# Third pass of a four-layer graph network in the order of block size, with the dense work of each block inside the pass

### What is the reference?

```python
# ln(x): (x - mean) / sqrt(var + 1e-5) over the 96 features
h = relu(ln(x)); x = x + concat(h, segment_sum(h[src] * w, dst)) @ W0.T + b0        # pass 1
h = relu(ln(x)); a = h + segment_sum(relu(h[src] + edge_attr @ We + be), dst)       # pass 2
g = relu(a @ W1 + b1) @ W2 + b2; x = x + relu(batchnorm(g))
h = relu(ln(x)); m = relu(h[src]) + 1e-7                                            # pass 3
ex = exp(m - segment_max(m)[dst]); s = segment_sum(ex * m, dst) / segment_sum(ex, dst)
x = x + (h + s) @ W3 + b3
h = relu(ln(x)) @ W4; e = leaky_relu((h @ att_src)[src] + (h @ att_dst)[dst])       # pass 4
x = x + tanh(softmax-weighted segment_sum of h[src], with self loops, + bias4)
```

### What does the change do?

The blocks are sorted by how many tiles they have, on the chip, ahead of pass 1 (`step_order`, 13 exchanges between VectorE and TensorE). It yields the rows that pass 3 runs by: block, slot, tile and original number of each step, and a second list of source indices, which is gathered, turned and stored between passes 1 and 2. A tile shared by two blocks is still gathered once, and the neighbour's step is done with it. The rows of the old order are stored and loaded back for pass 4.

From iteration 11 on, each iteration of pass 3 also carries the work of one finished block, a job: division, product with W3, residual, normalisation (root by Ln and Exp and one correction step), product with W4, and the store of its table rows. Five jobs are left for after the pass. `dense(2)`, `dense(3)` and the chunked table store of pass 4 are gone; its gather waits for the 98 stores. The 128x98 rows `H3` of pass 4 become `H` and a small tile of scores.

```diff
+WAIT = 11
...
+        JOB = 3 * D + 2 * P + 16
+        TAILN = NB - (ITERS - WAIT)
...
+        def with_jobs(eng, stages, load, jobs):
+
+            top, earliest = max(s[0] for s in stages), min(s[0] for s in stages)
+
+            def issue(g, first, limit):
+                for lag, fn in stages:
+                    c = first - lag
+                    if 0 <= c < limit:
+                        if lag == earliest and load is not None and c % HALF == 0:
+                            load(g + c // RING, c % RING)
+                        fn(g + c // RING, c % RING)
+
+            def body(g, limit, depth):
+                for j in range(RING):
+                    issue(g, top + j, limit)
+                    for at, late, fn in jobs:
+                        if at == j and late <= depth:
+                            fn(g - late if isinstance(g, int) else g + (-late), None)
+
+            for i in range(top):
+                issue(0, i, STEPS)
+            with eng.Fori(0, WAIT) as g:
+                body(g, STEPS, -1)
+            body(WAIT, STEPS, 0)
+            with eng.Fori(WAIT + 1, ITERS - 1) as g:
+                body(g, STEPS, 1)
+            body(ITERS - 1, RING, 1)
+            for at, late, fn in jobs:
+                if late:
+                    fn(ITERS - 1, None)
+            for at, late, fn in jobs:
+                for i in range(TAILN):
+                    fn(ITERS + i, i)
...
             for L in range(4):
+                if L == 2:
+                    sp.wait_ge(added, 2 * (STEPS + 1))
+                    sp.wait_ge(s_rstored, 16 * 8)
+                    for i, t in enumerate((block_of_step, slot32_of_step, natural_of_step, t1_of_step, done_of_tile)):
+                        sp.dma_start(t, rows_dram[i:i + 1, :]).then_inc(s_rloaded, 16)
+                    sp.wait_ge(s_idx, 32)
+                if L == 3:
+                    sp.wait_ge(added, 3 * (STEPS + 1))
+                    for i, t in enumerate((block_of_step, t1_of_step, done_of_tile)):
+                        sp.dma_start(t, rows_dram[5 + i:6 + i, :]).then_inc(s_rloaded, 16)
                 for h in range(COLS // HALF):
-                    stage_indices(h, h * HALF)
+                    stage_indices(idx2_dram if L == 2 else idx_dram, h, h * HALF)
...
+                if L == 1:
+                    pool.wait_ge(order_v, 13)
+                    for c in range(SCH):
+                        pool.indirect_dma_start(psrc[:, c, :].bitcast(I32), None, src, bass.IndirectOffsetOnAxis(ap=ti[:, c:c + 1], axis=0))\
+                            .then_inc(s_er, 16)
                 if L == 2:
...
-                if L == 3:
-                    for c in range(CH):
-                        e, m = A2[:, cut(c), 0:D], A2[:, cut(c), D:2 * D]
-                        pool.wait_ge(dv_inv, (c + 1) * DU)
-                        pool.tensor_tensor(e, e, m, ALU.mult).then_inc(message, 1)
-                        pool.wait_ge(message, c + 1)
-                        pool.tensor_tensor(H[:, cut(c), :], H[:, cut(c), :], e, ALU.add).then_inc(dv_div, 1)
-                pool.wait_ge(tab_wr[L], 16 * CH)
+                pool.wait_ge(tab_wr[L], 16 * CH if L < 3 else 16 * NB + 16)
                 def body(g, count):
...
+                def turn(which, g, i):
+                    b = job_place(i)[which]
+                    pe.wait_ge(jv, of_job(JV, ("input", "normal")[which], g, i))
+                    pe.transpose(PS[0:D, job_bank(2 * which, i), 0:P], b, ident[:, :]).then_inc(jp, 1)
+
+                def project(which, g, i):
+                    t = job_place(i)[2 + which]
+                    pe.wait_ge(ja, of_job(JA, ("copy1", "relu2")[which], g, i))
+                    w = (w3, w4x)[which]
+                    pe.matmul(PS[:, job_bank(2 * which + 1, i), 0:(D, D + 3)[which]], t, w[:, :], start=True, stop=True).then_inc(jp, 1)
+                    with_jobs(pe, [(0, sum_tile)], None, [
+                        (7, 0, lambda g, i: turn(0, g, i)), (10, 0, lambda g, i: project(0, g, i)),
+                        (15, 0, lambda g, i: turn(1, g, i)), (1, 1, lambda g, i: project(1, g, i))])
 
...
+            def step_order():
+                wide = lambda r: r.rearrange("p (c e) -> p c e", c=4)
+                def bank(first, part):
+                    return PS[part, first:first + 4, 0:SW // 4]
+
+                def after(k):
+                    dve.wait_ge(order_p, k)
+
+                def ready(ins):
+                    link(ins)
+                    dve.nop(nofuse=True).then_inc(order_v, 1)
+
+                rows = slice(0, NB)
...
+                def own(i):
+                    link(dve.tensor_scalar(own_tiles[rows, :], count[rows, :], t_base[:, i:i + 1], None, ALU.is_ge))
+                    ready(dve.scalar_tensor_tensor(out=own_rows[rows, :], in0=count[rows, :], scalar=t_end[:, i:i + 1], in1=own_tiles[rows, :],
+                                                   op0=ALU.is_lt, op1=ALU.mult))
+
+                dve.wait_ge(s_io, 11)
+                own(0)
+                after(9)
+                link(dve.tensor_tensor(wide(tile_at), wide(count), bank(0, slice(0, P)), ALU.add))
+                link(dve.tensor_tensor(wide(scratch[0:1, :]), wide(tile_at[0:1, :]), bank(4, slice(0, 1)), ALU.subtract))
...
+            act.wait_ge(order_v, 13)
+            for i, r in enumerate((placed[0:1, :], placed[32:33, :], placed[64:65, :], placed[96:97, :], done_at[0:1, :])):
+                act.dma_start(rows_dram[i:i + 1, :], r).then_inc(s_rstored, 16)
...
+            def turned_copy(which, g, i):
+                t = job_place(i)[2 + which]
+                act.wait_ge(jp, of_job(JP, ("turn1", "turn2")[which], g, i))
+                act.activation(t[0:D, :], PS[0:D, job_bank(2 * which, i), 0:P], (ACT.Copy, ACT.Relu)[which]).then_inc(ja, 1)
+
+            def deviation_root(g, i):
+                cols = job_place(i)[5]
+                act.wait_ge(jv, of_job(JV, "centred", g, i))
+                act.activation(job_place(i)[0], job_place(i)[1], ACT.Square, accum_out=cols[:, 7:8]).then_inc(ja, 1)
+                act.wait_ge(ja, of_job(JA, "square", g, i))
+                act.activation(cols[:, 8:9], cols[:, 7:8], ACT.Ln, bias=col[:, 5:6], scale=1.0 / D).then_inc(ja, 1)
+                act.wait_ge(ja, of_job(JA, "log", g, i))
+                act.activation(cols[:, 8:9], cols[:, 8:9], ACT.Exp, scale=-0.5).then_inc(ja, 1)
+
+            def place_rows(g, i):
+                b = act.value_load(block_of_job[:, bass.DynSlice(g, 1)], min_val=0, max_val=NB - 1)
+                rows, ps = job_place(i)[4], PS[:, job_bank(3, i), :]
+                act.wait_ge(jp, of_job(JP, "product2", g, i))
+                if i is None:
+                    act.wait_ge(tab_wr[3], g * 16 + (16 - 16 * WAIT))
+                act.copy(rows, ps[:, 0:D + 3])
+                act.copy(H[:, bass.DynSlice(b, 1), :].rearrange("p a f -> p (a f)"), ps[:, 0:D])
+                act.copy(scores[:, bass.DynSlice(b, 1), :].rearrange("p a f -> p (a f)"), ps[:, D + 1:D + 3]).then_inc(ja, 1)
+                act.wait_ge(ja, of_job(JA, "placed", g, i))
+                act.dma_start(tab[3].rearrange("(b p) f -> b p f", p=P)[bass.DynSlice(b, 1), :, :].rearrange("a p f -> (a p) f"),
+                              rows[:, 0:D + 2]).then_inc(tab_wr[3], 16)
+
+            act.sem_inc(tab_wr[3], 16)
+            act.preload_act_table_set("natural_log_exp_and_others")
+            act.wait_ge(s_rloaded, 16 * 5)
+            with_jobs(act, [(0, follow_steps(2)), (0, exponent)], None, [
+                (10, 0, lambda g, i: turned_copy(0, g, i)), (14, 0, deviation_root), (2, 1, lambda g, i: turned_copy(1, g, i)), (4, 1, place_rows)])
 
             def follow_attention(g, k):
...
+            def load_by_size(g, k):
+                load_blocks_and_slots(g, k)
+                dve.load(nats[k:k + HALF], natural_of_step[:, bass.DynSlice(g * RING + k, HALF)])
+
-                    s = g * RING + k
+                    s = dve.snap(nats[k], min_val=0, max_val=STEPS - 1) if L == 2 else g * RING + k
-                    pipelined(dve, (0, one_hot), (1, product), (3, add), load=load_blocks_and_slots)
+                    with_jobs(dve, [(0, one_hot), (1, product), (3, add)], load_by_size, [
+                        (4, 0, message_rows), (10, 0, norm_rows), (13, 0, finish_rows)])
                 dve.wait_ge(added, add_base + STEPS)
 
...
+            def message_rows(g, i):
+                b = job_block(g)
+                e, m = A2[:, bass.DynSlice(b, 1), 0:D].rearrange("p a f -> p (a f)"), A2[:, bass.DynSlice(b, 1), D:2 * D].rearrange("p a f -> p (a f)")
+                if i is None:
+                    dve.wait_ge(added, g * RING + (2 * (STEPS + 1) + 1))
+                else:
+                    dve.wait_ge(added, 3 * (STEPS + 1))
+                    if i == 0:
+                        for n in range(TAILN):
```

(147 more changed lines are left out.)

211 lines of the change are left out of this document (144 added, 67 removed).

### Where does the old version spend its time?

One profiled execution on the slowest core, in us unless ns is written; L12 is line 12 of the kernel. 1 busy time (PEld: TensorE's weight loads), 2 busy tenths in 40 slices (PEclk: granted clock), 3 DMA queues, 4 the chain that ended last, 5 costly groups with the idle time before them and its releaser, 6 DMA issues.

```text
span 8744.8 us, 185357 instructions
## 1 busy us (share of the span) xinstructions
PE 5818.4 (67%) x18518; PEld 4004.3 (46%) x18519; DVE 5575.7 (64%) x21911; ACT 2209.5 (25%) x7658; POOL 6076.4 (69%) x6320
## 2 busy tenths in 40 slices
PE   3777777778555566556546666666655777777775
PEld 2444444446444444444423334433334555555554
DVE  5555555556666666666776666666676777777677
ACT  0000000001222222222333333333332333333334
POOL 4777777774577777777357777777743777777775
PEclk6555555555555555555656665666555555555555
DMA  5443344332333333333021111111102222222222
GB/s 106 97 96 96 94 96 96 95 95 67 75 81 81 81 82 82 81 81 81 22 47 40 40 40 40 40 40 40 40 13 52 70 69 69 69 69 70 68 70 62
DMA packets 950739, 597.11 MB, mean 68 GB/s; under 512 B 760095, under 2 KB 823103, under 8 KB 950688
## 3 DMA queue, kind: packets, MB, share of 16 engines
q0 software_dynamic: 200896, 311.00, 16.4%
q10 hardware_dynamic: 564918, 250.29, 10.9%
q1 hardware_dynamic: 184874, 35.32, 2.3%
HBM read 486.57 MB, written 109.40 MB: 68 GB/s over the span
## 4 chain that ended last, share of the span: by engine, by line
POOL 61%; issue 25%; DVE 5%; PE 3%; DMA 3%; POOLq 1%; ACT 1%; DVEq 1%; ACTq 0%; SPq 0%
POOL gathered_rows L485 48%; POOL R L485 12%; DMA R<-table,staged_index 2%; PE PS L561 1%; DVE R L1038 1%; PE PS L576 1%; DVE ln_mean L964 0%; DVE ln_rstd L973 0%; POOLq L483 0%; DMA gathered_rows<-table,staged_index 0%; PE PS L569 0%; DVE R L968 0%; PE PS L581 0%; PE PS L570 0%; PE PS L572 0%
## 5 line engine op out<-in xcount | busy, mean ns | idle before, releaser
L485 POOL DMA_INDIRECT gathered_rows<-table,staged_index x4689 | 4464.2, 952 | 1838.0 <-issue 1418.3
L613 PE MATMUL PS<-work 128*128 128x96 f32 (+1 forms) x6656 | 2517.7, 516 | 1536.6 <-ACT work L794 786.2
L613 PEld LDWEIGHTS PS<-work 128*128 128x128 f32 x6656 | 1609.8, 301 | 2444.4 <-DVE work L1121 1280.8
L1130 DVE TENSOR_TENSOR R<-R,PS 128x96 f32 (+1 forms) x4992 | 1432.0, 287 | 869.2 <-PE PS L613 748.0
L485 POOL DMA_INDIRECT R<-table,staged_index x1563 | 1483.9, 949 | 585.8 <-issue 452.6
L653 PE MATMUL PS<-gathered_rows,work 128*128 128x98 f32 x3328 | 1170.5, 471 | 471.7 <-ACT gathered_rows L883 389.4
L613 PE MATMUL PS<-gathered_rows,work 128*128 x3328 | 929.4, 432 | 476.6 <-ACTq L740 263.3
L1100 DVE TENSOR_SCALAR work<-iota,dst_in_block 128x128 f32<-128x128 f32 x3328 | 1035.5, 311 | 304.2 <-issue 294.7
L613 PEld LDWEIGHTS PS<-gathered_rows,work 128*128 128x128 f32 x3328 | 763.3, 313 | 984.5 <-issue 978.9
L653 PEld LDWEIGHTS PS<-gathered_rows,work 128*128 128x128 f32 x3328 | 856.1, 318 | 644.3 <-ACT gathered_rows L883 420.1
L1115 DVE TENSOR_TENSOR work<-gathered_rows,R 128x96 f32<-128x96 f32 x1664 | 432.9, 260 | 670.9 <-ACTq L740 640.3
(11 more groups left out here) (205 smaller groups left out, 4148.8 us busy)
## 6 DMA issues: line engine op xcount, KB each, us to landing
edge_products<-R ACTq DMA_DIRECT2D x416, 192.0 KB
R<-edge_products ACTq DMA_DIRECT2D x1664, 48.0 KB
gathered_rows<-table,staged_index POOLq DMA_INDIRECT x4689, 2.4
R<-dst_rows_of_step ACTq DMA_DIRECT2D x208, 256.0 KB
R<-in_eaT ACTq DMA_DIRECT2D x416, 64.0 KB
R<-table,staged_index POOLq DMA_INDIRECT x1563, 2.5
table<-R SPq DMA_DIRECT2D x21, 672.0 KB, 4.8
staged_index<-src_of_tile SPq DMA_DIRECT2D x784, 4.0 KB
```

The lines of the kernel that those rows point to most:

```text
L485: pool.indirect_dma_start(ering[L][:, k, 0:W], None, tab[L], bass.IndirectOffsetOnAxis(ap=ib[:, k % COLS:k % COLS + 1], axis=0)).then_inc( ...
L613: pe.matmul(PS[:, k % 4, 0:W], sel[:, k % 4, :], rhs, start=True, stop=True).then_inc(summed[L], 1)
L1130: dve.tensor_tensor(ab, ab, PS[:, k % 4, 0:W], ALU.add).then_inc(added, 1)
```

### How long did it take before?

| | |
|---|---|
| median of the runs | 8756.89 us |
| profiled execution, its span | 8746.65 us, 8744.8 us |
| granted TensorE clock, mean | 0.537 of full speed |
| POOL, DVE, PE, ACT busy over the span | 69%, 64%, 67%, 25% |
| chain that ended last | POOL 61%, issue 25%, DVE 5% |
| 4370 to 6350 us (pass 3), 1980 us: POOL, DVE, PE, ACT busy | 1445.0, 1314.3, 1291.4, 727.6 us |
| 4500 to 6300 us: gathers on POOL | 1437, 948 ns each; idle before them 437.9 us, 429.6 of it "issue" |
| 4500 to 6300 us: one-hots, products, adds on DVE | 1526 x 317 ns, 1527 x 260 ns, 1527 x 354 ns |
| 4500 to 6300 us: DVE product waiting for ACT | 311.3 us, 215 times |
| 4500 to 6300 us: table loads on ACT | 95 x 1283 ns |
| 7000 to 8000 us: DVE operations on 1 to 16 columns | 134 to 200 ns each |

### What was predicted before the run?

Pass 3, bound by GpSimd's gathers before, was to become bound by VectorE; 8757 - 235 (gap) + 72 (sorting) + 5 (around pass 2) + 130 (pass 3) = 8729 us, range 8635 to 8825 us.

### What happened to the run time?

New time over old: 1.0304, so slower.

The changed kernel took 9009.38 us (three runs, 9008.83 to 9023.25) against 8756.89 us before: a ratio of 1.0304, 95% interval 1.0290 to 1.0317. It is slower by about 250 us, and the profiled execution has a span of 9007.5 us against 8744.8.

The account below looks back on a forecast made before the run.

Parts of the forecast that it names:

- The sorting: Ahead of pass 1: some 17 passes over 1664 columns, 40 bf16 products, linked operations, exchanges and store add 72 us.
- That VectorE becomes the bound: Pass 3: job work takes VectorE past the gathers' 18.9 us, 1.4 us more per iteration in 93 iterations, 130 us.
- third register load, both halves: Pass 3, VectorE: a job adds a third register load, 1.2 us per iteration for both halves.
- two reads of the block number: Pass 3, VectorE: a job reads its block number twice, 0.4 us per iteration.
- ten operations of the job: Pass 3, VectorE: reciprocal 0.61 us, four operations of 0.26 to 0.30, the rest 0.13 to 0.20, 2.6 us together.
- waiting for ScalarE: Pass 3, VectorE: no such wait in the 4.2 us per job; waits for ScalarE's root only in the slower case.
- The 16 steps and the old loads: Pass 3, VectorE: 0.85 us a step and 1.22 us for each of two register loads, 16.0 us per iteration.
- the way to the slower side: Jobs' chained waits hold VectorE another 1 us per iteration: pass 3 grows 220 us, kernel 8820 us; slower by over 0.2%: 0.33.
- The gap behind pass 3: Between last gather of pass 3 and first of pass 4: about 235 of 282 us removed, all on the path.
- The five last jobs: Behind pass 3: five jobs stay in the gap, estimated at 32 us, overlapped.
- The draining: Behind the last gather of pass 3: draining of the last steps stays, 12 us.
- The second index list around pass 2: Around pass 2: 5 us added, as the ring fills meanwhile.

### Why was the prediction wrong?

**The main cause.** The per-block work that moved into pass 3 made VectorE, and no longer GpSimd's gathers, the bound of that pass. An iteration of 16 steps went from 18.9 us, set by the gathers, to 23.5, set by VectorE, and pass 3 from 1964.6 us to 2358.3: 394 us more, against 201 us saved behind the pass. The sorting ahead of pass 1 cost another 68. With the blocks still in the order of size and all register loads of the steps kept, but without the per-block work, pass 3 took 1959.7 us. So that work is what carried it over the bound, and the new order by itself costs the pass nothing that shows.

**That VectorE becomes the bound: right; by how much: wrong, and this is the step that failed.** The prediction gave VectorE 16.0 us an iteration and 4.2 us for the job, 1.4 us over the gathers and 130 us for the pass. Measured are 23.5 us, 4.6 over. Over 93 iterations that is 428 us, of which some 35 show only behind the last gather, as the backlog of VectorE. The terms of the 4.2 us, one by one, from one iteration of the trace:

| term, us per iteration | forecast | measured |
|---|---|---|
| third register load, both halves | 1.2 | 2.5 |
| two reads of the block number | 0.4 | 1.1 |
| ten operations of the job | 2.6 | 3.1 |
| waiting for ScalarE | 0 | 1.3 |
| sum | 4.2 | 7.9 |

(The terms are rounded; the sum is of the unrounded ones.) The 16 steps and the old loads took 15.6 us (13.2 + 2.4) instead of 16.0, so 23.5 in all.

- *Register loads.* The forecast took the third load at 0.6 us each time, half of the 1.22 us that the two old loads stop VectorE for. It takes 0.81, and makes the load of block numbers that follows it 0.82 instead of 0.60. With it left out (and so with wrong sums, as a measure only) pass 3 was 151 us shorter and the kernel took 1.0125 times the time before, instead of 1.0304. It is the largest single term that the runs isolated.
- *Reads of one number.* 0.2 us each was set without a row of such a read. VectorE stops 0.52 to 0.55 us for each. With one read instead of two, pass 3 was 54 us shorter.
- *The job's operations.* The reciprocal was put at 0.61 us from a large one (8.56 us for 14 blocks); a single one is 0.75 us, and behind it and the multiplication the next operation starts 0.15 to 0.17 us after the end of the one it needs, where operations that need not wait overlap.
- *ScalarE.* It places the rows of a finished block (a read of the block number, three copies, a wait for them and the store) in the middle of the exponentials. VectorE's product, which runs one step behind the one-hot, needs such an exponential, so VectorE stands 1.27 us. The prediction named another 1 us of waits as the way to the slower side, for ScalarE's root and for the job's own results, and left it out of the sum. The size came near, but not the place: VectorE does not stand where it needs the root. No run took this wait away alone, so its share is read from the trace.

With third load and second read both left out, which again gives wrong sums, the iteration was 20.75 us, half a microsecond over the 20.2 that was forecast for the whole change. Pass 3 then took 2114.2 us and the kernel 1.0018 times the time before (1.0008 to 1.0028).

**The gap behind pass 3: right in kind, 34 us off.** 235 us less was forecast, 201 was measured (282.4 to 81.5 us). The five last jobs took 34 us, close to the 32 forecast. The draining took 48 us and not the 12 of before, because VectorE, now the bound, was behind by most of the ring when the last gather was issued.

**The sorting: right, and 4 us off.** Pass 1 began 68.1 us later (229.93 instead of 161.79 us); 72 was forecast. The second index list around pass 2, put at 5 us, cost nothing that shows: the first gather of pass 3 is 67.2 us later.

**ScalarE's tables did not matter.** By the Trainium skill, page "ScalarE: Activation LUTs", section "Table sets: the hidden batching unit", one set holds both exp and ln, so that the jobs' root needs no reload between them. The trace agrees: ScalarE made 103 table loads of 1283 ns in pass 3 before, and after the change one, ahead of the pass. That gain was off the path, as the gathers were the bound before and VectorE was after.

### What carries over to other kernels?

When work moves into a loop whose bound is another engine, budget the receiving engine by its time from one iteration's start to the next in a stretch where nothing holds it up, register loads included, and not by its busy share: VectorE was 66% busy in the pass before, but by its pace (15.6 us for the steps and the old loads) it had only 3.3 of 18.9 us to spare, close to the 2.8 forecast. Count each register load and each read of an index from memory as 0.3 to 0.8 us of a standing engine, more if it comes behind a read of certain other partitions (below), and each wait for another engine in the middle of a short pipeline as a whole stop. The gap to be saved (282 us) must be set against the extra per iteration times the number of iterations (93): more than 3.0 us an iteration over the old pace loses all of it.

### What did the runs show of the hardware?

- What a load of registers from a row in SBUF takes depends on the load ahead of it in the same queue. On VectorE, from 5000 to 6000 us of each trace, a load of eight registers took 0.60 us behind one from the same partition (blocks and slots, both in partition 0) and 0.81 to 0.83 us in partition 64 behind a load from partition 0, or in partition 0 behind one from 64 or 96. A read of one number in partition 96 took 0.54 us behind a load from partition 0, but 0.32 to 0.34 us behind one from partition 64. So it is not every change of partition that costs the 0.2 us. ScalarE shows the same: its reads of one number in partition 32 took 0.28 us behind a load from partition 0 or 32, and 0.47 us behind one from 96. In these traces the surcharge came between the rows in partitions 0 and 32 and those in 64 and 96, and nowhere else. Why is not shown, and no run moved a row.
- With the third load gone and one read of the block number, the loads of block numbers behind slots and behind a job's read came in turn, and ranged from 0.60 to 0.84 us with a median of 0.72.
- VectorE starts no other work while its queue loads registers, although the first load begins while the operation ahead still runs (at 5419.95 us, in an operation that lasts until 5420.10): 4.9 us of every 23.5. By the Trainium skill, page "Trainium Architecture — The Big Picture", section "Inside one NeuronCore", each engine has an instruction stream of its own. The trace agrees: the 2.50 us are idle time of VectorE alone, and TensorE and ScalarE stand only because their next step waits for its one-hot.
- The code of pass 4 is the same in the changed kernel and in all its variants, but not its stops. From 7000 to 8600 us the idle "issue" time of VectorE was 17 us in the changed kernel, 159 us without the third load, 177 us with load and second read both left out, and 277 us with one read of the block number alone, in single stops of up to 3.8 us. In the same stretch the queue that fetches instructions moved 5 packets in the changed kernel and 209 to 211 in each of the three others (packets, MB, share; the changed kernel, then the one with one read):

```profile
q14 instruction: 5, 0.04, 0.0%
...
q14 instruction: 209, 1.71, 0.4%
```

  By the Trainium skill, page "Advanced Engine Details and Errata", section "ISA Cache", an engine's instructions come in lines of 256 of which two are held, so that a shift of a loop against the lines could cost refetches. The trace agrees so far that refetches come and go with edits elsewhere in the kernel. They alone do not make pass 4 longer: with the end it took 2057.3 us in the changed kernel, 2060.3 without the third load and 2055.5 with both left out, and 2089.2 us only with one read alone. There the gathers of pass 4 have left the chain of waits, which runs over TensorE and VectorE. Why the stops fell so much harder on VectorE in that kernel, no run here tests.
